# Moving the soft mixture's normalisation into the stage before it, and an attention's first scores between its projections

**Trace summary.** The page is one execution under the profiler, slowest core; times in us unless marked ns, Lnnn a source line. Parts: engine busy times, 40 slices in busy tenths (PEclk is TensorE's granted clock), DMA queues, the critical chain, the costliest instruction groups (busy, mean ns, idle before and its releaser), DMA issues. The chain is left out here.

```text
span 2189.7 us, 47251 instructions
## 1 busy us (share of the span) xinstructions
PE 1973.3 (90%) x18167; PEld 1504.4 (69%) x18167; DVE 1550.5 (71%) x3176; ACT 1230.3 (56%) x2804; POOL 814.6 (37%) x708
## 2 busy tenths in 40 slices
PE   6669999999996899969999995997998899999986
PEld 3469999999984666636666663775685566666666
DVE  5689999999997888834444436665585666666666
ACT  2298888888871777723323323884522466666641
POOL 4324544445462333224445454441000333333333
PEclk8599999999997999979999997997999899999995
DMA  2000000000002000033454330001000000000001
GB/s 88 19 1 8 14 9 13 14 9 14 8 8 81 9 9 6 2 90 84 92 122 100 78 79 22 8 1 55 0 1 12 1 5 4 5 5 5 1 1 40
DMA packets 41566, 61.67 MB, mean 28 GB/s; under 512 B 9624, under 2 KB 18368, under 8 KB 40960
## 3 DMA queue, kind: packets, MB, share of 16 engines
q1 hardware_dynamic: 41344, 58.66, 11.1%
HBM read 56.03 MB, written 2.62 MB: 27 GB/s over the span
## 5 line engine op out<-in xcount | busy, mean ns | idle before, releaser
L909 POOL TENSOR_TENSOR a_probs<-a_probs,a_rsums 128x1024 f32<-128x1024 f32 x64 | 121.3, 1896 | 364.7 <-DVE a_rsums L957 364.7
L1615 POOL TENSOR_TENSOR f_h<-f_gated,f_w_spread 128x512 f32<-128x512 f32 x128 | 161.5, 1267 | 195.4 <-PE f_acc L1761 87.5
L1669 DVE TENSOR_TENSOR f_gated<-f_silu,f_up 128x512 f32<-128x512 f32 x128 | 87.0, 685 | 183.8 <-PE f_up L1746 171.8
L1709 ACT ACTIVATE f_silu<-f_gate 128x512 f32<-128x512 f32 x128 | 76.4, 597 | 231.4 <-PE f_gate L1746 231.3
L2453 ACT ACTIVATE f_combine<-f_logits,f_neg_row_max 128x128 f32<-128x128 f32 x512 | 198.5, 395 | 2.0 <-DVE f_neg_row_max L2311 2.0
L2272 POOL TENSOR_TENSOR f_slot_sum<-f_slot_sum,f_logits 128x512 f32<-128x512 f32 x96 | 122.8, 1279 | 171.8 <-DVE f_slot_max L2390 137.9
L2280 POOL TENSOR_TENSOR f_acc<-f_acc,f_row_factor 128x512 f32<-128x512 f32 x128 | 136.9, 1071 | 62.1 <-ACT f_logits L2460 39.9
L1761 PEld LDWEIGHTS f_acc<-f_down,f_h 128*128 128x128 f32 x1024 | 129.0, 192 | 42.9 <-issue 38.0
L2514 PE MATMUL f_give_bank<-f_y,f_combineT 128*128 128x128 f32 x1024 | 139.6, 280 | 13.7 <-DVE f_y L2360 9.5
L945 DVE TENSOR_REDUCE a_negmax<-a_score_bank 128x8 f32<-128x1024 f32 x64 | 78.3, 1224 | 101.3 <-PE a_score_bank L1091 101.1
L2541 PE MATMUL f_logit_bank<-f_phi,f_xT 128*128 128x128 f32 x1024 | 137.1, 280 | 3.1 <-ACT f_logits L2433 3.1
(11 more groups left out here) (331 smaller groups left out, 4938.9 us busy)
## 6 DMA issues: line engine op xcount, KB each, us to landing
f_w_spread<-f_routing_rows SPq DMA_DIRECT2D x64, 512.0 KB, 10.1
f_w<-in_f_w SPq DMA_DIRECT2D x16, 256.0 KB, 2.5
a_cT<-in_ctxT SPq DMA_DIRECT2D x16, 192.0 KB, 2.7
f_gate_up<-in_f_guT SPq DMA_DIRECT2D x1, 2048.0 KB, 7.8
out<-x_resident SPq DMA_DIRECT2D x8, 256.0 KB, 2.4
c_cT<-in_ctxT SPq DMA_DIRECT2D x8, 192.0 KB, 2.7
a_ctx<-in_ctx SPq DMA_DIRECT2D x8, 192.0 KB, 2.5
f_phi<-in_f_phi SPq DMA_DIRECT2D x1, 1024.0 KB, 6.0
```

Of the source, the lines that this page charges most:

```text
L909: nc.gpsimd.tensor_tensor(probs[:, u], probs[:, u], rsums[:, u, :].unsqueeze(2).to_broadcast([S, 8, S]), ALU.mult).then_inc(normalised, 1)
L1615: nc.gpsimd.tensor_tensor(h[:, u % KEPT, :], gated[:, u % 2, :], w_spread[:, u // PER, u % PER, :], ALU.mult).then_inc(weighted, 1)
```

**Starting point.**

| what | before |
|---|---|
| time, median of 3 runs | 2186.98 us (2185.02 to 2190.29) |
| the profiled execution's own time | 2191.51 us |
| its span in the profile | 2189.7 us |
| TensorE matmul busy | 1973.3 us (90%) |
| VectorE busy | 1550.5 us (71%) |
| ScalarE busy | 1230.3 us (56%) |
| GpSimd busy | 814.6 us (37%) |
| mean granted TensorE clock | 0.937 |

**Computes.**

```python
# x: (32, 128, 128)
def _L0_xattn_ref(visual_features, text_features, Wv, bv, Wt, bt):      # cosine
    v = jnp.einsum('bsd,hd->bsh', visual_features, Wv) + bv
    t = jnp.einsum('bsd,hd->bsh', text_features, Wt) + bt
    dots = jnp.einsum('bih,bjh->bij', v, t)
    vn = jnp.linalg.norm(v, axis=-1)
    tn = jnp.linalg.norm(t, axis=-1)
    denom = jnp.maximum(vn[:, :, None] * tn[:, None, :], EPS)
    return dots / denom
...
def _L0_ffn_ref(x, phi, W, b):                                          # soft mixture
    N, P = (64, 32)
    logits = jnp.einsum('bmd,dnp->bmnp', x, phi)
    dispatch = jax.nn.softmax(logits, axis=0)
    combine = jax.nn.softmax(logits.reshape(bsz, m, n * p), axis=-1).reshape(bsz, m, n, p)
    slots = jnp.einsum('bmd,bmnp->bnpd', x, dispatch)
    y = jnp.einsum('bnpd,nde->bnpe', slots, W) + b[None, :, None, :]
    out = jnp.einsum('bnpd,bmnp->bmd', y, combine)
    return out
...
def _L3_xattn_ref(query, context, w_q, w_kv, w_out, b_out):             # 16 heads of 64
    q = query @ w_q
    k, v = jnp.split(context @ w_kv, 2, axis=-1)
    scores = jnp.einsum('bhqd,bhkd->bhqk', q, k) * SCALE
    attn = jax.nn.softmax(scores, axis=-1)
    out = jnp.einsum('bhqk,bhkd->bhqd', attn, v)
    return out.reshape(B, NQ, INNER) @ w_out + b_out
...
x = x + jnp.tanh(g_xattn[0]) * _L0_xattn_ref(_layernorm(x, axis=-1), ctx_768, ...)
x = x + jnp.tanh(g_ffn[0]) * _L0_ffn_ref(_layernorm(x, axis=-1), ...)
...
x = x + jnp.tanh(g_xattn[3]) * _L3_xattn_ref(_layernorm(x, axis=-1), ctx_768, ...)
...
```

**Modification.** The soft mixture's layer norm becomes a `Norm` object with eight slots, made before the cosine layer and handed to both. In the cosine layer's step t, VectorE takes the statistics of group t - 2 (updated one step before) and normalises group t - 3, both ahead of the rescaling, and GpSimd makes the inverse deviation of group t - 2 at the end of its step. The soft mixture is left with the eighth group's statistics and the normalising of the seventh and eighth. Its turns no longer stand ahead of the logits: TensorE turns group 0, and then group t + 1 in step t beside the logits of unit t; ScalarE copies the turned rows in the same steps.

In the last attention the first scores go between the projections: the scores of pair 0 after the 8th, those of pair 1 after the 16th, those of pair 2 after the turn that follows the 24th. At the first two places TensorE waits until every bank written so far has been emptied. VectorE's shifts and sums and ScalarE's exponentials of pairs 0 and 1 move between their emptyings accordingly.

```diff
@@ -249,7 +249,7 @@
                 nc.scalar.activation(core.gates[:, :], raw[:, :], ACT.Tanh)
 
 
-def layer0_cosine(core, ctxT, wvT, bv, wtT, bt, ahead):
+def layer0_cosine(core, ctxT, wvT, bv, wtT, bt, ahead, next_norm):
 
 
 
@@ -314,6 +314,8 @@
                         nc.gpsimd.tensor_tensor(diagonal[:, s], core.ident[:, :].unsqueeze(1).to_broadcast([S, G, S]),
                                                 inverse[:, s, 1].unsqueeze(2).to_broadcast([S, G, S]),
                                                 ALU.mult).then_inc(diagonal_done, 1)
+                    if there(t - 2):
+                        next_norm.gpsimd_rstd(pool, 0, t - 2, t - 2)
 
             @block.vector
             def _(dve):
@@ -356,6 +358,11 @@
                         if t + 3 == 2:
                             dve.wait_ge(core.x_landed[1], 16)
                         norm.vector_stats(dve, *at(t + 3))
+                    if there(t - 2):
+                        dve.wait_ge(updated, t - 1)
+                        next_norm.vector_stats(dve, 0, t - 2, t - 2)
+                    if there(t - 3):
+                        next_norm.vector_normalise(dve, 0, t - 3, t - 3)
                     if there(t - 1):
                         rescale(t - 1)
                     if there(t):
@@ -964,13 +971,18 @@
                     nc.vector.scalar_tensor_tensor(out=x, in0=mix_bank[:, 0:D], scalar=core.gates[:, 3:4],
                                                    in1=x, op0=ALU.mult, op1=ALU.add).then_inc(updated, 1)
 
-                for n in range(1, PROJECTIONS, 2):
+                for n in range(1, TILES, 2):
                     empty_start(n)
                 shift(FIRST, 0)
+                for n in range(TILES + 1, 2 * TILES, 2):
+                    empty_start(n)
+                total(FIRST, 0)
                 shift(FIRST, 1)
-                total(FIRST, 0)
+                for n in range(2 * TILES + 1, PROJECTIONS, 2):
+                    if n == 2 * TILES + 5:
+                        total(FIRST, 1)
+                    empty_start(n)
                 shift(FIRST, 2)
-                total(FIRST, 1)
 
                 def group(at, before, after, after2):
                     for p in range(PAIRED):
@@ -1032,10 +1044,12 @@
                                          out_bank[:, :].rearrange("p (t q) -> p t q", t=4), ACT.Copy).then_inc(oT_ready, 1)
 
                 for n in range(0, PROJECTIONS, 2):
+                    if n == TILES + 4:
+                        exponentiate(FIRST, 0)
+                    if n == 2 * TILES + 4:
+                        exponentiate(FIRST, 1)
                     empty_start(n)
                 norm.scalar_copy(act, *SECOND)
-                exponentiate(FIRST, 0)
-                exponentiate(FIRST, 1)
                 copy_turned(FIRST, 0)
                 exponentiate(FIRST, 2)
 
@@ -1130,11 +1144,14 @@
                     if n >= 4:
                         pe.wait_ge((start_by_act, start_by_dve)[n % 2], (n - 4) // 2 + 1)
                     project(0, n, start_banks[n % 4]).then_inc(start_projected, 1)
+                    if n in (TILES - 1, 2 * TILES - 1):
+                        pe.wait_ge(start_by_act, (n + 1) // 2)
+                        pe.wait_ge(start_by_dve, (n + 1) // 2)
+                        scores(FIRST, n // TILES)
                 norm.tensor_turn(pe, *SECOND)
+                scores(FIRST, 2)
                 pe.wait_ge(start_by_act, PROJECTIONS // 2)
                 pe.wait_ge(start_by_dve, PROJECTIONS // 2)
-                for p in range(3):
-                    scores(FIRST, p)
                 turn(FIRST, 0)
 
                 def group(at, before, after, after2):
@@ -2153,7 +2170,7 @@
                         last.then_inc(mixed, 1)
 
 
-def layer1_soft_moe(core, held, w, bias):
+def layer1_soft_moe(core, norm, held, w, bias):
 
 
 
@@ -2180,10 +2197,8 @@
         logit_banks = [bank("logit0"), bank("logit1")]
         slot_bank, turn_bank = bank("slot"), bank("turn")
         expert_banks, give_banks = [bank("expert0"), bank("expert1")], [bank("give0"), bank("give1")]
-        xn, xT = sb("xn", [S, B, D]), sb("xT", [D, B, S])
         phi_s, = held.tiles
         acc = sb("acc", [S, B, D])
-        stats, mv, veps, rstd = sb("stats", [S, B, 6]), sb("mean_var", [S, B, 2]), sb("var_eps", [S, B]), sb("rstd", [S, B])
         raw = sb("logits", [S, RING, G, CH])
         back, backT = sb("combine", [S, BACKS, G, CH]), sb("combineT", [CH, TURNED, G, S])
         slots, y = sb("slots", [D, KEPT, G, CH]), sb("y", [CH, KEPT, G, D])
@@ -2194,9 +2209,9 @@
         slot_sum, sums, rsums = sb("slot_sum", [S, G, CH]), sb("sums", [S, CH]), sb("rsums", [S, 3, CH])
         row_part, row_sum = sb("row_part", [S, 3, B]), sb("row_sum", [S, B])
         row_r, row_g = sb("row_r", [S, B]), sb("row_gate", [S, B])
-        stats_done, mv_done, veps_done, rstd_done = (
-            sem(n) for n in ("stats_done", "mv_done", "veps_done", "rstd_done"))
-        xn_done, turned, xT_ready, cleared = (sem(n) for n in ("xn_done", "turned", "xT_ready", "cleared"))
+        norm.take_over(None)
+        cleared = sem("cleared")
+        LATE = GROUPS - 1
         logits, flips, dispatched, expanded, returned = (
             sem(n) for n in ("logits", "flips", "dispatched", "expanded", "returned"))
         raws, exps, backs, slots_kept, backT_kept, factors = (
@@ -2243,13 +2258,7 @@
 
             @block.gpsimd
             def _(pool):
-                for g in range(GROUPS):
-                    pool.wait_ge(mv_done, g + 1)
-                    nc.gpsimd.tensor_tensor(veps[:, group(g)], mv[:, group(g), 1], core.eps[:, group(g)],
-                                            ALU.add).then_inc(veps_done, 1)
-                    pool.wait_ge(veps_done, g + 1)
-                    nc.gpsimd.tensor_tensor(rstd[:, group(g)], veps[:, group(g)], core.minus_half[:, group(g)], ALU.pow)\
-                        .then_inc(rstd_done, 1)
+                norm.gpsimd_rstd(pool, 0, LATE, LATE)
                 nc.gpsimd.memset(acc[:, :, :], 0.0).then_inc(cleared, 1)
                 nc.gpsimd.memset(row_sum[:, :], 0.0).then_inc(cleared, 1)
                 pool.wait_ge(cleared, 2)
@@ -2285,21 +2294,9 @@
             @block.vector
             def _(dve):
                 nc.vector.memset(neg_row[:, 2, :], BIG).then_inc(rows_new, 1)
-                for g in range(GROUPS + 2):
-                    if g < GROUPS:
-                        for b in range(g * G, g * G + G):
-                            last = nc.vector.bn_stats(stats[:, b, :], core.X[:, b, :])
-                        last.then_inc(stats_done, 1)
-                    if 1 <= g <= GROUPS:
-                        dve.wait_ge(stats_done, g)
-                        for b in range((g - 1) * G, g * G):
-                            last = nc.vector.bn_aggr(mv[:, b, :], stats[:, b, :])
-                        last.then_inc(mv_done, 1)
-                    if g >= 2:
-                        dve.wait_ge(rstd_done, g - 1)
-                        for b in range((g - 2) * G, (g - 1) * G):
-                            nc.vector.tensor_scalar(xn[:, b, :], core.X[:, b, :], mv[:, b, 0:1], rstd[:, b:b + 1],
-                                                    ALU.subtract, ALU.mult).then_inc(xn_done, 1)
+                norm.vector_stats(dve, 0, LATE, LATE)
+                norm.vector_normalise(dve, 0, LATE - 1, LATE - 1)
+                norm.vector_normalise(dve, 0, LATE, LATE)
 
                 def new_maxima(c, m):
                     k = m // GROUPS % 3
@@ -2410,12 +2407,15 @@
 
             @block.scalar
             def _(act):
-                for g in range(GROUPS):
-                    act.wait_ge(turned, g + 1)
-                    nc.scalar.activation(xT[:, group(g), :].rearrange("d b t -> d (b t)"), expert_banks[g % 2][:, :],
-                                         ACT.Copy).then_inc(xT_ready, 1)
+                def keep_rows(g):
+                    act.wait_ge(norm.turned, g + 1)
+                    nc.scalar.activation(norm.xT[:, g, :], expert_banks[g % 2][:, :], ACT.Copy).then_inc(norm.xT_ready, 1)
+
+                keep_rows(0)
 
                 def step(due, chunk_due, t, i):
+                    if t + 1 < GROUPS:
+                        keep_rows(t + 1)
                     at = due(KEEP_TURNED)
                     if at:
                         n, c, g, m = at
@@ -2468,14 +2468,16 @@
 
             @block.tensor
             def _(pe):
-                for g in range(GROUPS):
-                    pe.wait_ge(xn_done, g * G + G)
+                def turn_rows(g):
+                    pe.wait_ge(norm.xn_done, g + 1)
                     if g >= 2:
-                        pe.wait_ge(xT_ready, g - 1)
+                        pe.wait_ge(norm.xT_ready, g - 1)
                     for j in range(G):
-                        last = nc.tensor.transpose(expert_banks[g % 2][:, j * S:(j + 1) * S], xn[:, g * G + j, :],
```

(19 more changed lines are left out.)

**Forecast.** At both pipeline starts no engine is full and a chain of waits sets the time. From 2187 us, 12 net for the soft mixture and 8 for the attention come off, giving 2167 us, range 2159 to 2175.

**Outcome.** The edit saved 1.3% of the run time.

| what | before | after |
|---|---|---|
| time, median | 2186.0 us (4 runs, 2184.84 to 2190.29) | 2157.19 us (4 runs, 2155.23 to 2162.14) |
| ratio to before, 95% interval | | 0.987 (0.9854 to 0.9886) |
| the profiled execution's own time | 2191.51 us | 2162.14 us |
| its span in the profile | 2189.7 us | 2160.3 us |

A forecast was written before the change was run, and what follows sets the result against it.

The forecast's parts named there:

- 12 and 8 us: Forecast net savings: 12 us at the soft mixture's start after the cosine layer's cost, 8 us at the last attention's start.
- the starts shift everything behind them: Soft mixture's and last attention's starts: chains of waits set the time there, and what they save shifts everything behind them.
- The cosine layer pays 2 us: Cosine layer: VectorE gets some 2.4 us more a step against 1.68 us idle, costing about 2 us in all.
- The soft mixture, 14 us before that cost: Soft mixture's start: chunk 0's maxima come near 102 instead of 115.79, saving about 14 us.
- the pace of the first eight units: Soft mixture's start: TensorE needs about 1.6 us a unit, more at first; from logits at about 84, eight end near 100.
- set VectorE aside: Soft mixture's start: VectorE, busy with the late groups until about 89, is no later than the maxima near 102.
- The attention, 6 to 9 us, taken as 8: Last attention's start: projections end about 4 us later, turns 0 and 1 follow near 1697 and 1701, saving 6 to 9.

**Why the prediction had the direction and the places right, and the size too small.**

The main cause of the result is that two pipelines start earlier: the soft mixture's by 15.7 us, because its normalising had moved into VectorE's waits in the layer before, and the last attention's by 12.4 us, because the first pairs' exponentials and sums run beside the projections (some 3 of the 12.4 are TensorE's clock, which no longer falls in the waits that closed). Each half was also run alone: the soft mixture's half gave a ratio of 0.9931 (15.1 us), the attention's half 0.9941 (12.9 us), and their product is 0.9872 against 0.987 measured for both. The forecast was 12 and 8 us. The 8 lies outside the interval of the attention's half (9.2 to 16.6 us); the 12 lies inside that of the soft mixture's (9.2 to 21.2), so that it was too small rests on the traces: from the cosine layer's last update to the first maxima it took 35.8, 36.3 and 36.3 us in three traces with the old soft mixture, and 17.8 and 17.9 in two with the new one.

**That the starts shift everything behind them: right.** From chunk 0's maxima the lead, read at VectorE's instructions, stayed between 15.3 and 16.6 us until the perceiver layer starts, some 1200 us later. From the turn of the attention's third pair the lead stayed at 30.7 us in total for some 380 us.

**The cosine layer pays 2 us: neither shown nor refuted.** The last update came 2.2 us later in the profiled execution, although some 2.3 us of VectorE's work were added to each of several steps (0.84 for statistics, 0.38 for their means, where the forecast put 0.5, and 1.08 for the normalising); most of it went into waits. But executions differ there by as much: the last update starts at 78.3, 78.5 and 80.0 us in three traces with the old cosine layer, and at 78.3, 81.8 and 82.2 us in three with the new one.

**The soft mixture, 14 us before that cost: this term was mis-sized, it is 17.9.** The step that failed is the pace of the first eight units. The prediction gave TensorE 1.6 us a unit and more for a slow start, 16 us in all from the first logits, so that its logits would set the moment of the maxima, 19.8 us after the stage's start. In the trace the eight units took 12 us: the logits started at 85.75, and the eighth unit's were there for ScalarE to copy at 97.78. The third unit's logits start at 89.61, the fourth's at 91.02, 1.41 us apart, and already the second's eight matmuls took 1.06 us, where the first's took 2.08: TensorE's granted clock was 0.53 in the stage's first 4.1 us (84.0 to 88.1) and 1.00 from there to 100.0. The maxima came 16.1 us after the stage's start, at VectorE's own pace: it was free at 90.9, after the eighth group's normalising, and then worked for 9.2 us without a break. TensorE's chain was close behind: from the end of the eighth copy (98.38) VectorE needs 1.2 us to the maxima, so they could not have come before 99.6, an estimate from these rows, against 100.09. The prediction set VectorE aside by the moment at which it is free (about 89, by a stage that starts 1.8 us earlier than it does now) and left out what VectorE then still has to do for the eight units, 9.5 us in the trace before (106.30 to 115.79). With the normalising left in the layer before, but all eight turns put back ahead of the logits, the logits started 5.75 us later, counted from the cosine layer's last update, and the maxima only 2.4. So of the 17.9 us, 15.5 are the moved normalising and 2.4 the turns beside the logits, by one execution of that kernel.

**The attention, 6 to 9 us, taken as 8: mis-sized too, it is 12.4.** The projections were forecast to end 4 us later and ended 4.5 later; the turn of pair 0 was forecast 6 us earlier and came 6.3 earlier; the turn of pair 1 was forecast 9 us earlier and came 10.75 earlier. The step that failed is twofold. The 8 lay between these two, though it is the latest pair that the pipeline goes on from: the turn of pair 2 came 12.45 us earlier, 37.54 us after the first projection against 49.99, and this is what stayed. And the forecast put TensorE's clock at nothing, while the old trace's durations held a clock that had fallen in the waits: granted 0.71 on average over 29 us of the attention's start before the change, with turns of 1.94 us, and 1.00 around the same turns after it, with turns of 1.09. With the old order and nothing new but matmuls in TensorE's waits whose results nobody reads, the clock stayed at 1.00 and pair 2 was turned 2.8 us earlier. Closing TensorE's waits so paid twice here, for the wait and for the work next to it. The Trainium skill, on its page "TensorE: Matmul & The Clock Gate", Part 1, says that "the default state is throttled, and activity releases the throttle"; the trace with the filled waits agrees, with its 1.00 against 0.71.

**The rest of the profiled pair's lead belongs to no part of the change.** The perceiver layer, untouched, gave 2.1 us there. With the attention's half alone that layer took 180.3 us, with the filled waits 185.2, and up to it both have the code of the kernel before, in which it took 186.2: executions differ by more than this lead. At the attention's end 1.6 us of the lead were lost again in the profiled execution, where the last turn took 1.94 us and the next mixing 3.62; with the attention's half alone the lead did not shrink there.

What stays open: the clock's share of the attention's gain rests on single executions, 2.8 us against one with the old order and 4.5 against another. What the cosine layer pays is not resolved, and what each added instruction costs there was not taken apart. Nor was it run what the turns beside the logits would bring without the moved normalising.

**What to carry to other kernels.**

Where a stage begins with a preparation of all its groups before the first one is used, look in the stage before for an engine that waits, and prepare there the groups that are already final; here it bought 17.9 us, at a cost of 2.2 us in the profiled pair. When a gain at the start of a pipeline is to be sized, follow each engine to the event that releases the steady state, take the latest of them, and count the gain there and not at the first earlier event. Durations of TensorE read next to its waits can hold a lower clock (here 1.94 us for turns that took 1.07 with the waits filled); read the granted clock there before taking them for what the work takes once the waits are gone.

**What the runs showed of the hardware.**

At the last attention's start before the change TensorE waited 1.5 to 4.8 us at a time between pieces of work, and its granted clock was 0.71 on average over 29 us, between its levels of 1.00 (2.4 GHz) and 0.50 (1.2 GHz). Eight 128x128 turns took 1.94 us there, and 1.06 to 1.09 us at a granted clock of 1.00, where the waits were filled or shorter (1.4 us at most).

VectorE's normalising of one group, four instructions from SBUF to SBUF, takes 1.08 us alone and took 4.14 us beside GpSimd's memset of 3.51 us, which had started 0.09 us before it. The first of the four instructions alone took 3.56 us, where the median of its kind is 0.34; all six traces show the same. The Trainium skill, on its page "SBUF — State Buffer", section "Who interferes with whom", says that a VectorE instruction in a two-port mode and a GpSimd instruction exclude each other for a whole instruction; the trace agrees with the exclusion, while in which mode these instructions ran no row shows. After the change this stands on the path to the first maxima: VectorE began with the logits at 90.88, right after it. Whether a later memset would win the 3 us was not tried; by the trace little can be won, some 0.5 us by the estimate above, since the eighth unit's logits were copied only at 98.4, 1.7 us ahead of the maxima.

An untouched layer of some 180 us took between 180.3 and 186.2 us in six executions, so a lead of 2 us inside a pair of traces is not evidence for a part of a change.
